# A graph network's last projection in two halves, and two weight matrices loaded and turned earlier

### What is the reference?

```python
x = x + _L0_gnn_ref(_layernorm(x), L0_gnn_W, edge_weight, src, dst)
x = x + _L0_ffn_ref(_layernorm(x), ...)              # 8 experts, the best 2 of each node
x = x + _L1_gnn_ref(_layernorm(x), L1_gnn_W, ...)
x = x + _L1_ffn_ref(_layernorm(x), ...)
x = x + _L2_gnn_ref(_layernorm(x), ...)              # three convolutions
x = x + _L2_ffn_ref(_layernorm(x), ...)              # 8 experts, the best 2 of each node
x = x + _L3_gnn_ref(_layernorm(x), edge_index, L3_gnn_W, L3_gnn_b)
x = x + _L3_ffn_ref(_layernorm(x), ...)

def _L1_gnn_ref(h, W, gamma, beta, src, dst, e):
    z = jnp.einsum('nd,hod->nho', h, W)
    ...
def _L3_gnn_ref(x, edge_index, W, b):
    dst, src = (edge_index[0], edge_index[1])
    agg = jnp.zeros_like(x).at[dst].set(x[src])      # the last edge of a node wins
    h = jnp.concatenate((x, agg), axis=-1)
    return h @ W.T + b                               # W is 256 x 512
```

### What does the change do?

The fourth layer's projection becomes two projections of 256 values each, the first on the nodes' own rows and the second in place on the gathered rows; the bias is added between them. `GatherLast` counts the landings in one counter for each batch of five tiles, and the second projection waits for a batch at that batch's first tile. The plain weights of the second and of the fourth graph part are loaded by a background stage ahead of the expert part before them, and are turned inside it, between `OrderTiles` and `RoutedExperts`.

```diff
+class TurnLoaded(Stage):
+    def __init__(self, c, plain, out, rows, K):
...
+    def load(self, W):
+        return self.plain, W.rearrange("(r p) k -> p r k", p=P)
+
+    def tensor(self, pe):
+        for b in range(self.blocks):
+            for r in range(self.parts):
+                ins = pe.transpose(self.c.bank[b][:, r * P:(r + 1) * P], self.plain[:, r, b * P:(b + 1) * P],
+                                   self.c.ident[:, :])
+            ins.then_inc(self.turned.sem, 1)
+
+    def scalar(self, act):
+        for b in range(self.blocks):
+            act.wait_ge(self.turned.sem, self.t0 + b + 1)
+            act.copy(self.out[:, b, :], self.c.bank[b][:, 0:self.rows])
...
-        self.landed = c.counter("last_features_landed", 0)
-        self.n0 = self.landed.reserve(16 * TILES)
+        self.landed = [c.counter(f"chunk_rows{i}_landed", 0) for i in range(BATCHES)]
+        self.n0 = [s.reserve(16 * BATCH) for s in self.landed]
+
+    def wait_for(self, eng, i):
+        eng.wait_ge(self.landed[i].sem, self.n0[i] + 16 * BATCH)
...
-                                    ).then_inc(self.landed.sem, 16)
-        pool.wait_ge(self.landed.sem, self.n0 + 16 * TILES)
+                                    ).then_inc(self.landed[t // BATCH].sem, 16)
+        for i in range(BATCHES):
+            self.wait_for(pool, i)
...
             do(OrderTiles(c, route))
+            if turn is not None:
+                do(turn[0], turn[1])
             if own_too:
...
-    w1 = do(TurnWeights(c, T["L1_gnn_W"].rearrange("h o k -> (h o) k"), D, D))
+    w1 = TurnLoaded(c, c.w_area[:, 1024:2048], c.w_area[:, 0:1024], D, D)
+    plain1 = do(Load(c, [w1.load(T["L1_gnn_W"].rearrange("h o k -> (h o) k"))]))
+    ffn(ffn0, 512, ACT.Gelu, "softmax", c.x, (gain, shift), "L0_ffn_W1", "L0_ffn_W2", False, strips, turn=(w1, plain1))
...
-    ffn(ffn2, 512, ACT.Relu, "softmax", c.x, None, "L2_ffn_W1", "L2_ffn_W2", False)
+    w3 = TurnLoaded(c, c.w_area[:, 1024:2048], c.w_area[:, 0:1024], D, 2 * D)
+    plain3 = do(Load(c, [w3.load(T["L3_gnn_W"])]))
+    ffn(ffn2, 512, ACT.Relu, "softmax", c.x, None, "L2_ffn_W1", "L2_ffn_W2", False, turn=(w3, plain3))
...
-    last_features = do(GatherLast(c, sums))
-    w3 = do(TurnWeights(c, T["L3_gnn_W"], D, 2 * D, [everywhere("L3_gnn_b", 0, D)]))
+    features = do(GatherLast(c, sums))
+    bias3 = do(Load(c, [everywhere("L3_gnn_b", 0, D)]))
     ffn3 = load_ffn(256, "L3_ffn_router_w", [], "L3_ffn_b1", "L3_ffn_b2", by_expert=True)
-    do(Steps(c, lambda dve: iter([dve.tensor_tensor(x, x, along(c.vec[:, 0:D], TILES), ALU.add)])))
...
-    def beside(dve, i, u, to):
-
-        to = to.rearrange("p (a d) -> p a d", a=1)
-        dve.tensor_copy(to[:, :, 0:D], third[:, tiles5(i, u), :])
-        return dve.tensor_scalar(to[:, :, D:2 * D], sums[:, tiles5(i, u), :], has_edge[:, tiles5(i, u)], None,
-                                 ALU.mult)
+    def own_row(dve, i, u, to):
+        return dve.tensor_copy(to.rearrange("p (a d) -> p a d", a=1), third[:, tiles5(i, u), :])
+
+    def last_row(dve, i, u, to):
+
+        if u == 0:
+            features.wait_for(dve, i)
+        return dve.tensor_scalar(to, to, has_edge[:, BATCH * i + u:BATCH * i + u + 1], None, ALU.mult)
...
-    do(Project(c, 2 * D, D, w3.out, beside, add, "vector"), last_features)
+    do(Project(c, D, D, w3.out[:, 0:2, :], own_row, add, "vector"))
+    do(Steps(c, lambda dve: iter([dve.tensor_tensor(x, x, along(c.vec[:, 0:D], TILES), ALU.add)])), bias3)
+    do(Project(c, D, D, w3.out[:, 2:4, :], last_row, add, "vector", kept_rows=sums))
     do(RowStats(c, c.x))
```

More of the change, by code:

```diff
@@ L1509, in scalar @@
             act.copy(self.out[:, b, :], self.c.bank[b][:, 0:self.rows])
+class TurnLoaded(Stage):
+    def __init__(self, c, plain, out, rows, K):
+        self.c, self.parts, self.blocks, self.rows = c, rows // P, K // P, rows
+        self.plain = plain[:, 0:self.parts * K].rearrange("p (r k) -> p r k", k=K)
+        self.out = out[:, 0:self.blocks * rows].rearrange("p (b n) -> p b n", n=rows)
+        self.turned = c.counter("weights_turned")
+        self.t0 = self.turned.reserve(self.blocks)
+    def load(self, W):
[10 more added lines that the diff above has]
+            act.copy(self.out[:, b, :], self.c.bank[b][:, 0:self.rows])
 class Load(Stage):
@@ L3056, in network, with ffn @@
     counted = c.logits.rearrange("p t e -> p (t e)")[:, 0:TILES * 6]
-    def ffn(loaded, H, func, kind, src, affine, W1, W2, own_too, *join, onto=True, last=False):
+    def ffn(loaded, H, func, kind, src, affine, W1, W2, own_too, *join, onto=True, last=False, turn=None):
         out = x if onto else sums
@@ L3124, in network @@
     do(RowStats(c, c.x, twice=True), turned)
-    ffn(ffn0, 512, ACT.Gelu, "softmax", c.x, (gain, shift), "L0_ffn_W1", "L0_ffn_W2", False, strips)
-    w1 = do(TurnWeights(c, T["L1_gnn_W"].rearrange("h o k -> (h o) k"), D, D))
+    w1 = TurnLoaded(c, c.w_area[:, 1024:2048], c.w_area[:, 0:1024], D, D)
+    plain1 = do(Load(c, [w1.load(T["L1_gnn_W"].rearrange("h o k -> (h o) k"))]))
+    ffn(ffn0, 512, ACT.Gelu, "softmax", c.x, (gain, shift), "L0_ffn_W1", "L0_ffn_W2", False, strips, turn=(w1, plain1))
     affine1 = do(Load(c, [(c.vec[:, 0:D], T["L1_gnn_gamma"].rearrange("h o -> (h o)").partition_broadcast(P)),
```

### What did one profiled run look like?

How to read it: one execution, slowest core, us unless ns; L and a number is a source line. 1 busy time by engine, 2 the same in 40 slices (tenths; PEclk the granted TensorE clock), 3 DMA queues, 4 the chain that set the end, 5 groups by cost and what they waited for, 6 DMA issues and landing times.

```text
span 3965.1 us, 55697 instructions
## 1 busy us (share of the span) xinstructions
PE 2902.4 (73%) x14757; PEld 2115.9 (53%) x14757; DVE 2177.5 (55%) x5453; ACT 1092.5 (28%) x2949; POOL 1384.8 (35%) x1395
## 2 busy tenths in 40 slices
PE   0195378888856976946929999999988937954584
PEld 0053345454536975835927544466757726943474
DVE  6999477777764434056784423244356473342544
ACT  0193123333313432024520143411014013421232
POOL 0477577777733422564000000001000175312162
PEclk9997689999976997975969999999999957976697
DMA  0250244444444754810018400077834826742176
GB/s 15 25 60 2 80 143 158 155 160 154 158 85 149 253 169 156 276 30 17 6 61 257 138 0 0 0 236 217 244 115 143 263 55 207 225 148 84 47 228 210
DMA packets 288295, 508.74 MB, mean 128 GB/s; under 512 B 64062, under 2 KB 161382, under 8 KB 287686
## 3 DMA queue, kind: packets, MB, share of 16 engines
q1 hardware_dynamic: 236374, 402.08, 33.2%
q0 software_dynamic: 51696, 103.76, 8.9%
HBM read 404.19 MB, written 101.51 MB: 128 GB/s over the span
## 4 chain that ended last, share of the span: by engine, by line
PE 70%; DVE 14%; issue 5%; DMA 4%; POOL 2%; ACT 2%; POOLq 1%; SPq 1%; DVEq 1%; ACTq 1%
PE psum L1017 19%; PE psum L1317 12%; PE psum L836 7%; PE psum L2582 6%; PE psum L845 6%; PE psum L2593 6%; PE psum L636 4%; PE psum L2139 4%; PE psum L1307 3%; DVE arena L517 1%; DVE big_b L422 1%; PE psum L1105 1%; POOLq L216 1%; POOL rows_by_slot L2378 1%; PE psum L2569 1%
## 5 line engine op out<-in xcount | busy, mean ns | idle before, releaser
L1017 PE MATMUL psum<-big_a_rounded,arena_rounded 128*128 128x512 f32 (+1 forms) x3125 | 765.0, 401 | 95.5 <-DMA arena_rounded<-adjacency 95.5
L1017 PEld LDWEIGHTS psum<-big_a_rounded,arena_rounded 128*128 128x128 f32 (+1 forms) x3125 | 576.5, 188 | 243.8 <-issue 100.5
L795 POOL DMA_INDIRECT big_b<-table,edge_row x440 | 453.0, 1030 | 182.8 <-PE psum L845 100.4
L1317 PE MATMUL psum<-w_area,arena 128*128 128x256 f32 (+2 forms) x1400 | 429.7, 444 | 18.9 <-ACT arena L1383 8.6
L836 PE MATMUL psum<-big_b 128*128 128x512 f16 x1320 | 371.5, 392 | 29.2 <-DVE big_b L812 28.1
L810 DVE TENSOR_SCALAR big_b<-big_b,last_in_chunk 128x1600 f16<-128x1600 f16 x440 | 300.0, 682 | 158.8 <-PE psum L845 125.3
L1055 POOL TENSOR_TENSOR big_b<-big_b,w_area 128x256 f32<-128x256 f32 (+1 forms) x75 | 56.8, 792 | 870.9 <-ACT w_area L1046 870.9
L1317 PEld LDWEIGHTS psum<-w_area,arena 128*128 128x128 f32 x1400 | 285.9, 237 | 137.8 <-issue 97.9
L845 PE MATMUL psum<-big_b 128*128 128x256 f32 x880 | 313.8, 440 | 0.0
L2582 PE MATMUL psum<-arena,big_b 128*128 128x128 f32 x2240 | 287.7, 281 | 21.5 <-issue 10.9
L2582 PEld LDWEIGHTS psum<-arena,big_b 128*128 128x128 f32 x2240 | 271.5, 197 | 27.5 <-issue 15.2
(11 more groups left out here) (432 smaller groups left out, 4518.3 us busy)
## 6 DMA issues: line engine op xcount, KB each, us to landing
arena_rounded<-adjacency SPq DMA_DIRECT2D x250, 384.0 KB, 3.8
big_b<-in_L_ffn_W_dram SPq DMA_DIRECT2D x112, 512.0 KB, 4.1
arena_rounded<-adjacency SPq DMA_DIRECT2D x125, 448.0 KB, 4.3
arena_rounded<-adjacency SPq DMA_DIRECT2D x125, 352.0 KB, 3.6
arena<-rows_by_slot SPq DMA_DIRECT2D x168, 129.0 KB, 2.4
adjacency<-big_b SPq DMA_DIRECT2D x25, 800.0 KB
adjacency<-big_b SPq DMA_DIRECT2D x25, 768.0 KB, 3.9
big_a<-outputs_by_token SPq DMA_DIRECT2D x24, 640.0 KB, 6.6
```

Of the source, the lines that this page charges most:

```text
L795: pool.indirect_dma_start(self.rows[:, k % STEP, :], None, c.table, bass.IndirectOffsetOnAxis(ap=c.edge_row[:, k:k + 1], axis=0)).then_inc ...
L1017: ins = pe.matmul(out, left, self.parts[:, s, :], start=s == 0, stop=last, skip_group_check=True)
L1317: ins = pe.matmul(bank[:, 0:hi - lo], self.columns[:, u % 2, b * P:(b + 1) * P], self.w[:, b, lo:hi], start=b == 0, stop=b == self.blocks - 1)
```

### How long did it take before?

| | |
|---|---|
| time, median of 3 (lowest, highest) | 3959.42 us (3957.86, 3959.75) |
| the profiled execution: time, span | 3966.89 us, 3965.1 us |
| TensorE busy | 2902.4 us, 73% |
| VectorE busy | 2177.5 us, 55% |
| ScalarE busy | 1092.5 us, 28% |
| GpSimd busy | 1384.8 us, 35% |
| chain that ended last, by engine | PE 70%, DVE 14%, issue 5%, DMA 4% |
| mean granted clock of TensorE | 0.87 of full speed |

### Did it help?

Change in run time: -0.73%.

The changed kernel takes 3930.11 us (median of 4 runs, 3924.77 to 3937.82) against 3959.59 us before (4 runs, 3957.86 to 3961.16). The ratio is 0.9927, with a 95% interval from 0.991 to 0.9945: 29.5 us, or 0.7%, faster.

What follows compares the result with a forecast made beforehand. The prediction took the fourth layer's end of gathering to bound the kernel where the change acts. Its terms, 27 + 4 - 1 = 30 us off 3959.4 us, gave 3929 us, range 3919 to 3943 us.

Steps and rivals of the forecast that it cites:

- that term: Fourth layer's projection: the own rows' half runs during gathering, so the projection ends near 3658 or 3660 us; gives 27 us.
- The own half: Projection of the nodes' own rows under the gathers: 35 us, including joints and slow start, from 3584 to about 3619 us.
- The bias addition: Between the projection's two halves: follows the own half for 6.82 us and ends near 3626 us.
- The second half: Projection of the gathered rows: 25 tiles at 1.08 us and a slow start, unrolled without joints, about 32 us.
- joints between batches of five: In the fourth layer's projection: some 4 us in the own half, none in the unrolled second half.
- The early weights: Between first and second layer: VectorE's 4.39 us wait for weights to be loaded and turned goes, 4 us more gained.
- the turning in the two expert parts: Ahead of both expert loops: about 2 us each if unhidden; mostly hidden behind scattered rows, so 1 us cost in all.
- Landing by batches: Fourth layer's gathers: VectorE's copies and additions may stretch single gathers, but these have slack by batches; no separate size.
- The fear on the other side: Turning delays both expert loops and leaves TensorE's clock low; VectorE holds gathers back: about 3968 us; slower had chance 0.02.

### Why was the prediction right?

The forecast was 3929 us, from 3919 to 3943 us; 3930.11 us was measured.

**The main cause.** The projection of the nodes' own rows now runs while GpSimd gathers the rows of their last edges. TensorE was busy for 1.94 of 41 us there, and is busy for 30.93 of 35 us now; the fourth graph part went from 133.6 to 105.7 us, which is 27.9 of the 29.5 us. With both halves made to wait for the gathers, and everything else of the change kept, the kernel took 3970.33 us against 3962.27 us for the kernel before: the gain was gone.

**The size of that term.** It was put at 27 us and measured 27.9 us. The own half was put at 35 us and took 34.0 us (3577.4 to 3611.4 us). The bias addition takes 6.83 us on either side. The prediction's terms, 35, 6.8 and 32 us, add up to an end at 3658 us, which would be 29 us; it named 3658 or 3660 us, took the later and so 27 us, and gave no reason for the 2 us. They are about what the next step missed, so part of the agreement is luck.

**The second half, a step that missed by 2 us.** It was put at 32 us because, being unrolled, it should have had no joints between batches of five. It took 34.2 us (3618.37 to 3652.59 us). The joints are there. The changed kernel's timeline at one of them, TensorE's products alone:

```profile
3625.55 1.03 PE L1317 MATMUL psum<-w_area,arena 128*128 128x256 f32 x4
...
3626.64 1.03 PE L1317 MATMUL psum<-w_area,arena 128*128 128x256 f32 x4
...
3628.27 1.10 PE L1317 MATMUL psum<-w_area,arena 128*128 128x256 f32 x4 [0.39 <-ACT arena L1379]
...
3629.43 1.03 PE L1317 MATMUL psum<-w_area,arena 128*128 128x256 f32 x4
```

Tiles follow at 1.09 us inside a batch, and at 1.63 us across its edge, where TensorE waits for ScalarE's columns. Four joints at 0.54 us are 2.2 us in a half: the prediction had 4 us for them in the own half, where they are as long (products at 3585.56 and 3587.19 us), and none in the second. The two buffers for the columns go by `u % 2`, so the fifth tile of a batch and the first of the next share one, and the helper `before(i, u)` makes that first tile wait for the tile just ahead of it and not for the one before that, in a loop or unrolled. That is read from the code and fits the row; no run took it away. The first tile also ran slowly, at half speed: its four products took 2.07 us, the second tile's 1.68 us, the others 1.03 us, which fits the two levels of the clock, 1.2 and 2.4 GHz. TensorE had been idle for 8.46 us under the bias addition, and from 3612 to 3620 us the mean granted clock was 0.61.

**The early weights.** The wait ahead of the second layer was put at 4 us and the turning in the two expert parts at 1 us in all. The wait of 4.39 us did go. But the way from the first scatter of the first expert part (GpSimd scatters the nodes' rows by expert ahead of the loop over tiles) to the second layer's statistics shortened by only 2.1 us (274.3 to 272.2 us; 270.6 us in the kernel whose second half waits for all gathers), so some 2.3 us were given back there, and in the third expert part 0.9 us more. That is 3.2 us instead of 1 us; the stretch varies by a microsecond or two between executions, so the size is rough. Only 0.9 us of the 2.3 us lie ahead of the loop, between its first scatter and its first tile (16.47 to 17.36 us), and 0.5 us of the 0.9 us (16.36 to 16.88 us). These 1.4 us stand just where the turning stands. The other 1.4 us of the first expert part lie in its loop and go with a lower clock, as told below. With the turning alone, and the fourth projection whole, the kernel took 3959.76 us against 3962.27 us, which cannot be told from no change. By stretches the terms are 27.9 + 4.4 - 3.2 = 29.1 us where the prediction had 27 + 4 - 1 = 30 us: the misses nearly cancel.

**What early weights are worth depends on the halves.** With the halves alone the kernel took 3942.74 us, 19.5 us less than before; the own half had to wait 6.25 us for its weights. With the weights alone the fourth graph part stayed at 133.6 us, since the gathers ended it; with the halves it fell from 110.6 to 105.7 us. The prediction took the own half to start at once and did not say that the early weights buy this start: 4.9 us of its 27 us hang on them.

**Landing by batches.** The prediction held that the gathers had slack, as the second half takes the late tiles last. They had more: with the second half waiting for all of them the kernel took 3932.38 us and the graph part 105.5 us. The last gather is issued at 3607.92 us and the second half begins at 3618.37 us. Nothing is gained by counting batches here.

**The fear on the other side** was that VectorE's work would hold the gathers back and that turned weights would leave TensorE's clock low, for 3968 us. The 25 gathers were issued in 30.2 us, each in about 0.95 us, beside 25 copies and 25 additions on VectorE. They took 35.7 us before, when the addition of the bias ran among them. Of the low clock something was seen. From its first tile to the second layer's statistics, less the wait of 4.39 us, the first expert loop took 253.4 us before and 254.8 us after. In its first 10 us TensorE's mean granted clock was 0.77 before and in the kernel with the halves alone; it was 0.66 in the changed kernel, 0.64 with the turning alone and 0.70 with both halves behind the gathers, and in the last two the loop took 254.5 and 254.7 us. In the kernel whose second half waits for all gathers, with the same turning, the clock was 0.80 and the loop took 253.3 us. So a low clock there went with 1.1 to 1.4 us, and the turning does not always bring it; that the turning is its cause in the other three is not shown.

### What carries over to other kernels?

A projection of concatenated inputs is a sum of projections: where one input is late and the other is there, the split lets the early part run under the wait, and it pays when the work moved under the wait is longer than what the extra passes cost, here 34 us under a wait of 41 us against 7 us (34.0 and 34.2 us for the halves, 61.1 us for the whole). A preparation taken off a stage is worth the wait it ended, not its length: the early weights gave 0 us in the fourth graph part while the gathers ended last, and 4.9 us once the halves had made them the last thing waited for. In executions that differ by 10 us or more, cut the two traces at common events and compare stretches; the fourth graph part came out at 133.6 us in both kernels with one projection, and within 0.2 us in the two that differ in the batch counters alone.

### What did the runs show of the hardware?

A long VectorE addition with both inputs in SBUF held up the indirect transfer that GpSimd issued under it. The kernel before, timeline in the fourth graph part:

```profile
3589.60 0.94 POOL L2987 DMA_INDIRECT big_a<-table,last_row  x1 [0.30 <-issue]
...
3590.84 6.58 POOL L2987 DMA_INDIRECT big_a<-table,last_row  x1 [0.30 <-issue]
...
3597.73 0.95 POOL L2987 DMA_INDIRECT big_a<-table,last_row  x1 [0.30 <-issue]
```

The gather issued under the bias addition (3589.78 us, 6.82 us long) took 6.58 us, its neighbours 0.95 us, and it ended 0.8 us after the addition. In the kernel with the turning alone the addition came earlier, and the gather issued under it took 7.23 us and again ended 0.8 us after it. With the addition behind the gathers, all 25 were issued in 30.05 to 30.23 us in four kernels; with it among them, in 35.7 and 36.4 us. Additions of 0.42 us with one input in PSUM, between the gathers of the own half, left them at 0.95 us.

The Trainium skill, page "SBUF — State Buffer", section "Who interferes with whom", has a VectorE instruction with two SBUF inputs contend with a GpSimd instruction that reads SBUF, and calls the port pair that they share an exclusive lock. The gathers read their row numbers from SBUF, and the trace agrees: 6.58 us instead of 0.95 us for the gather that was issued under the addition of two SBUF inputs, 0.94 us for the one issued 0.18 us ahead of that addition, and no stretching by the additions that read PSUM.
